# Edge counts of a graph layer: one-hots of source lane and joint key instead of whole sources, 50 targets at a time

### What is the reference?

```python
src = jax.random.randint(..., (20000,), 0, 1250)
dst = (1250 * jax.random.uniform(..., (20000,)) ** 2.0)      # low targets have more edges
_o = jnp.argsort(dst, stable=True); src = src[_o]; dst = dst[_o]
xn = _layernorm(x, axis=-1)
def sage_conv(x, src, dst, Wl, bl, Wr):
    summed = jax.ops.segment_sum(x[src], dst, num_segments=1250)
    cnt = jax.ops.segment_sum(jnp.ones((src.shape[0],)), dst, num_segments=1250)
    return (summed / jnp.maximum(cnt, 1.0)[:, None]) @ Wl.T + bl + x @ Wr.T
x = x + gnn(xn) + mix(xn)      # then an expert layer, a second graph layer and mix, a second expert layer
```

### What was edited?

A chunk's source is split into a tile (ten of them) and a lane (125), and the target and the source's tile are joined to one key, ten times the target plus the tile. For each chunk VectorE writes a one-hot of the lane (125 columns) and one of the key within the window (500 columns, 50 targets of 10 tiles), and one matmul adds their product into one bank. There are 25 windows of 50 targets, with four banks in turn, and 80 rows of 250 edges, two chunks each. The buffers of the one-hots are picked by a register. The first layer norm stands behind the fifth window; the second half of the 16-bit features is made by VectorE behind the last window. At the end of a window ScalarE copies the counts twice, once plainly for TensorE to take off and once, reordered, to the matrix. Scratch places and the window limits (for 25 windows) change with it; they are left out here.

```diff
@@ -23,8 +23,12 @@
 NT = N // NP
 KD = D // 128
 EC = 125
-CPR = 4
+CPR = 2
 ER = EDGES // (CPR * EC)
+WD = 50
+NW = N // WD
+HOTS = 4
+EARLY, ROOT_AT = 5, 4
 CH = [(0, 500), (500, 500), (1000, 250)]
 NC = len(CH)
 HEADS, HD = 8, 64
...
         h16 = H1[0:NP, 0:3100].bitcast(F16)
-        iota16 = h16[:, 0:N]
-        t16 = T1[0:NP, 3250:4628].bitcast(F16)
-        onesrc = [h16[:, N * (1 + b):N * (2 + b)] for b in range(2)] + [t16[:, N * b:N * (b + 1)] for b in range(2)]
-        onedst = [h16[:, N * 3 + 128 * b:N * 3 + 128 * b + NP] for b in range(2)] + [
-            t16[:, N * 2 + 128 * b:N * 2 + 128 * b + NP] for b in range(2)]
+        iota16 = h16[:, 0:WD * NT]
+        hot_lane = h16[:, 512:512 + 128 * HOTS].rearrange("p (b n) -> p b n", b=HOTS)[:, :, 0:NP]
+        hot_key = h16[:, 1024:1024 + 512 * HOTS].rearrange("p (b n) -> p b n", b=HOTS)[:, :, 0:WD * NT]
+        first16 = [h16[:, 3072 + 512 * b:3072 + 512 * b + WD * NT] for b in range(2)]
         zero16 = h16[:, 5376:5376 + 512]
         minus16 = h16[:, 5888:5888 + NP]
         one16 = h16[:, 6016:6017]
...
-        edge = H1[0:EC, 3100:3100 + 2 * CPR * ER].rearrange("p (a r) -> p a r", a=2 * CPR)
+        edge = H1[0:EC, 3100:3100 + 2 * CPR * ER].rearrange("p (a c) -> p a c", a=2)
+        tile_no, src_lane, key = (H1[0:EC, 3420 + 160 * i:3580 + 160 * i] for i in range(3))
...
-            for t in range(NT):
-                pool.wait_ge(x16_ready, t + 1)
-                b = xflat[0:NP, 4096 + 512 * (t % 2):4608 + 512 * (t % 2)]
-                if t >= 2:
-
-                    pool.wait_ge(x16_rest, t - 1)
-                nc.gpsimd.tensor_scalar(b, XN[0:NP, t, :], XSCALE, None, ALU.mult).then_inc(pstep, 1)
-                pool.wait_ge(pstep, t + 1)
-                nc.gpsimd.tensor_tensor(x16[1][:, t, :], b, x16[0][:, t, :], ALU.subtract).then_inc(x16_rest, 1)
-
...
-            def copy_window(w, to, counter):
-                for g in range(3):
-                    n4 = min(4, NT - 4 * g)
-                    nc.scalar.activation(to[:, 4 * g:4 * g + n4, w * NP:(w + 1) * NP],
-                                         psum[3 * (w % 2) + g][0:NP, 0:n4 * NP].rearrange("p (a n) -> p a n", n=NP),
-                                         ACT.Copy).then_inc(counter, 1)
-
-            roots(0)
-
-            act.wait_ge(xn_ready, NT)
-            for t in range(NT):
-                nc.scalar.activation(x16[0][:, t, :], XN[0:NP, t, :], ACT.Copy, scale=XSCALE).then_inc(x16_ready, 1)
-            for w in range(NT):
+            def copy_window(w, to):
+                return nc.scalar.activation(to[:, :, w * WD:(w + 1) * WD],
+                                            psum[w % 4][0:NP, 0:WD * NT].rearrange("p (n t) -> p t n", t=NT), ACT.Copy)
+
+            for w in range(NW):
+                if w == ROOT_AT:
+                    roots(0)
+                if EARLY + 2 <= w < EARLY + 2 + NT:
+                    t = w - EARLY - 2
+                    act.wait_ge(xn_ready, NT)
+                    nc.scalar.activation(x16[0][:, t, :], XN[0:NP, t, :], ACT.Copy, scale=XSCALE
+                                         ).then_inc(x16_ready, 1)
                 act.wait_ge(window_done, w + 1)
-                copy_window(w, atv, window_copied)
+                nc.scalar.activation(first16[w % 2], psum[w % 4][0:NP, 0:WD * NT], ACT.Copy).then_inc(window_copied, 1)
+                copy_window(w, atv).then_inc(window_copied, 1)
                 act.wait_ge(window_rest, w + 1)
-                copy_window(w, atl, rest_copied)
+                copy_window(w, atl).then_inc(rest_copied, 1)
             turned(0)
             act.wait_ge(L["cols"], 16)
             for a in range(2):
...
+            link(V.tensor_scalar(tile_no, edge[:, 0, :], float(NP), None, ALU.is_ge))
+            for t in range(2, NT):
+                link(V.scalar_tensor_tensor(out=tile_no, in0=edge[:, 0, :], scalar=float(NP * t), in1=tile_no,
+                                            op0=ALU.is_ge, op1=ALU.add))
+            V.scalar_tensor_tensor(out=src_lane, in0=tile_no, scalar=-float(NP), in1=edge[:, 0, :], op0=ALU.mult,
+                                   op1=ALU.add)
+            link(V.scalar_tensor_tensor(out=key, in0=edge[:, 1, :], scalar=float(NT), in1=tile_no, op0=ALU.mult,
+                                        op1=ALU.add))
             dve.wait_ge(lims_red, 1)
...
             V.tensor_copy(limi, limf).then_inc(lims_ready, 1)
-
-            norm(xraw, 1, wait_x=True)
-            normalize(xraw, XN)
-
             dve.wait_ge(lims_ready, 1)
+
             base = 0
             following = limits(dve, 0)
-            for w in range(NT):
+            for w in range(NW):
+                if w == EARLY:
+                    norm(xraw, 1, wait_x=True)
+                    normalize(xraw, XN)
                 lo, count = following
 
                 def make_row(i):
@@ -1005,18 +1010,25 @@
                     r = nc.s_assert_within(lo + i, 0, ER - 1)
                     for h in range(CPR):
                         dve.wait_ge(onehot_free, (base + i) * CPR + (h + 1))
-                        V.tensor_scalar(onesrc[h], iota16, edge[:, h, bass.ds(r, 1)], None, ALU.is_equal)
-                        V.tensor_scalar(onedst[h], iota16[:, w * NP:(w + 1) * NP], edge[:, CPR + h, bass.ds(r, 1)],
-                                        None, ALU.is_equal).then_inc(onehot_ready, 1)
+                        b = bass.ds(((base + i) % 2) * CPR + h, 1)
+                        c = bass.ds(r * CPR + h, 1)
+                        V.tensor_scalar(hot_lane[:, b, :].rearrange("p a n -> p (a n)"), iota16[:, 0:NP],
+                                        src_lane[:, c], None, ALU.is_equal)
+                        V.tensor_scalar(hot_key[:, b, :].rearrange("p a n -> p (a n)"), iota16,
+                                        float(w * WD * NT), key[:, c], ALU.add, ALU.is_equal).then_inc(onehot_ready, 1)
 
                 make_row(0)
-                if w < NT - 1:
+                if w < NW - 1:
 
                     following = limits(dve, w + 1)
                 with dve.Fori(1, count) as i:
                     make_row(i)
                 base = dve.snap(base + count)
 
+            for t in range(NT):
+                dve.wait_ge(x16_ready, t + 1)
+                V.scalar_tensor_tensor(out=x16[1][:, t, :], in0=XN[0:NP, t, :], scalar=XSCALE, in1=x16[0][:, t, :],
+                                       op0=ALU.mult, op1=ALU.subtract).then_inc(x16_rest, 1)
 
             for c, (c0, cn) in enumerate(CH):
                 p = take(dve, ("count", c))
...
-            pe.sem_inc(onehot_free, CPR)
+            pe.sem_inc(onehot_free, HOTS)
 
             def leave_rest(w):
 
-                pe.wait_ge(window_copied, 3 * (w + 1))
-                for g in range(3):
-                    n4 = min(4, NT - 4 * g)
-                    last = mm(psum[3 * (w % 2) + g][0:NP, 0:n4 * NP], minus16,
-                              atv[:, 4 * g:4 * g + n4, w * NP:(w + 1) * NP], start=False, stop=True,
-                              skip_group_check=True)
-                last.then_inc(window_rest, 1)
+                pe.wait_ge(window_copied, 2 * (w + 1))
+                mm(psum[w % 4][0:NP, 0:WD * NT], minus16, first16[w % 2], start=False, stop=True,
+                   skip_group_check=True).then_inc(window_rest, 1)
 
             base = 0
             following = row_count(pe, 0)
-            for w in range(NT):
+            for w in range(NW):
                 count = following
-                banks = [psum[3 * (w % 2) + g] for g in range(3)]
-                if w >= 2:
-                    pe.wait_ge(rest_copied, 3 * (w - 1))
-                for g in range(3):
-                    mm(banks[g][0:NP, 0:500], zero16[:, 0:NP], zero16[:, 0:500], start=True, stop=False,
-                       skip_group_check=True)
+                window = psum[w % 4][0:NP, 0:WD * NT]
+                if w >= 4:
+                    pe.wait_ge(rest_copied, w - 3)
+                mm(window, zero16[:, 0:NP], zero16[:, 0:WD * NT], start=True, stop=False, skip_group_check=True)
 
                 def add_row(row):
                     for h in range(CPR):
                         pe.wait_ge(onehot_ready, row * CPR + (h + 1))
-                        for t in range(NT):
-                            last = mm(banks[t // 4][0:NP, (t % 4) * NP:(t % 4 + 1) * NP],
-                                      onesrc[h][:, t * NP:(t + 1) * NP], onedst[h], start=False, stop=False,
-                                      skip_group_check=True)
-                        last.then_inc(onehot_free, 1)
+                        pe.sem_inc(hot_seen, 1)
+                        b = bass.ds((row % 2) * CPR + h, 1)
+                        mm(window, hot_lane[:, b, :].rearrange("p a n -> p (a n)"),
+                           hot_key[:, b, :].rearrange("p a n -> p (a n)"), start=False, stop=False,
```

(61 more changed lines are left out.)

### Where does the old version spend its time?

How to read it: one execution, slowest core, us unless ns; L and a number is a source line. 1 busy time by engine, 2 the same in 40 slices (tenths; PEclk the granted TensorE clock), 3 DMA queues, 4 the chain that set the end, 5 groups by cost and what they waited for, 6 DMA issues and landing times.

```text
span 1914.6 us, 29176 instructions
## 1 busy us (share of the span) xinstructions
PE 1616.2 (84%) x8229; PEld 924.7 (48%) x8230; DVE 978.0 (51%) x2730; ACT 275.5 (14%) x567; POOL 462.3 (24%) x324
## 2 busy tenths in 40 slices
PE   1899899999996792997998268988899899888986
PEld 0799565654445462545544234444444444444443
DVE  4998311022334565535747755554455555555544
ACT  0012100020001121101000011111111111111111
POOL 0600000000000350003210024444444444444444
PEclk9999889899995796998998579999999999999988
DMA  6000000100105345101001527776677897886664
GB/s 211 15 1 2 23 1 1 44 23 13 53 0 188 99 137 159 37 0 40 1 1 41 204 77 174 200 181 186 171 177 201 218 270 228 239 232 174 175 179 90
DMA packets 139051, 213.83 MB, mean 112 GB/s; under 512 B 10555, under 2 KB 80773, under 8 KB 138803
## 3 DMA queue, kind: packets, MB, share of 16 engines
q1 hardware_dynamic: 111956, 146.49, 22.9%
q0 software_dynamic: 27040, 66.60, 16.6%
HBM read 173.39 MB, written 40.71 MB: 112 GB/s over the span
## 4 chain that ended last, share of the span: by engine, by line
PE 52%; DMA 29%; DVE 7%; issue 7%; SPq 2%; POOL 1%; ACT 1%; POOLq 1%; DVEq 0%
DMA out<-T,W 21%; PE ps L1466 13%; PE ps L1398 7%; DMA T<-layer_norm_rows,W 6%; PE ps L1478 5%; PE ps L1631 5%; PE ps L1566 5%; PE ps L1550 4%; PE ps L1534 1%; PE ps L1445 1%; PE ps L1388 1%; DVE T L940 1%; PE ps L1430 1%; SPq L438 1%; DMA T<-in_x 1%
## 5 line engine op out<-in xcount | busy, mean ns | idle before, releaser
L1550 PE MATMUL ps<-AT,T 128*128 x872 | 393.9, 594 | 0.1
L606 POOL DMA_INDIRECT out<-T,W x108 | 205.3, 1901 | 403.4 <-DMA out<-T,W 239.0
L1550 PEld LDWEIGHTS ps<-AT,T 128*128 128x128 f32 x872 | 158.7, 192 | 157.7 <-issue 157.7
L1566 PE MATMUL ps<-AT,T 128*128 x432 | 224.5, 646 | 0.0
L583 POOL DMA_INDIRECT T<-layer_norm_rows,W x111 | 138.6, 1248 | 182.8 <-DVE W L923 148.7
L903 DVE TENSOR_TENSOR T<-W 125x1280 bf16<-125x1280 bf16 x112 | 167.1, 1492 | 0.1
L1534 PE MATMUL ps<-ident,T 128*128 128x128 f32 x504 | 84.5, 293 | 87.7 <-DMA T<-layer_norm_rows,W 80.8
L938 DVE CAST W<-W 128x1 uint32 x108 | 16.6, 154 | 245.7 <-PE ps L1566 203.1
L1534 PEld LDWEIGHTS ps<-ident,T 128*128 128x128 f32 x504 | 61.6, 148 | 162.6 <-DMA T<-layer_norm_rows,W 126.1
L1466 PE MATMUL ps<-W,XNT 128*125 128x512 f32 x320 | 139.4, 592 | 0.2 <-DVE XNT L1266 0.2
L1398 PE MATMUL ps<-AT,T 125*128 125x500 f16 (+1 forms) x480 | 98.5, 366 | 12.9 <-issue 11.5
(11 more groups left out here) (329 smaller groups left out, 2217.2 us busy)
## 6 DMA issues: line engine op xcount, KB each, us to landing
AT<-in_w SPq DMA_DIRECT2D x192, 512.0 KB
layer_norm_rows<-XN SPq DMA_DIRECT2D x20, 250.0 KB
W<-in_w1e SPq DMA_DIRECT2D x8, 512.0 KB, 4.4
W<-in_w2e SPq DMA_DIRECT2D x8, 512.0 KB, 5.5
T<-in_x SPq DMA_DIRECT2D x10, 250.0 KB
X<-in_x SPq DMA_DIRECT2D x10, 250.0 KB
XN<-expert_rows SPq DMA_DIRECT2D x10, 250.0 KB
out<-X SPq DMA_DIRECT2D x10, 250.0 KB
```

The lines of the kernel that those rows point to most:

```text
L606: nc.gpsimd.indirect_dma_start(out=m.sums, out_offset=bass.IndirectOffsetOnAxis(ap=m.idxs[j], axis=0), in_=ysb[j], in_offset=None, compute ...
L1550: last = mm(p, xt_[j][:, k * 128:(k + 1) * 128], weights(e, k * m.width, m.width), start=(m.gated and k == 0), stop=(k == KD - 1))
L1566: last = mm(psum[B_Y[j]][:, :], htb[j][:, c * 128:(c + 1) * 128], weights(e, KD * m.width + c * D, D), start=(c == 0), stop=(c == 1))
```

### How long did it take before?

| what | value |
|---|---|
| time, median of 3 runs | 1916.14 us (1909.35 to 1921.4) |
| span of the profiled execution | 1914.6 us |
| TensorE busy | 1616.2 us (84%) |
| TensorE loading weights | 924.7 us (48%) |
| VectorE busy | 978.0 us (51%) |
| GpSimd busy | 462.3 us (24%) |
| ScalarE busy | 275.5 us (14%) |
| ten count matmuls a chunk, L1631 | 1960 instructions |

### What happened to the run time?

Change in run time: +2.6%.

The changed kernel takes 1960.6 us (median of 5 runs, 1956.46 to 1975.73) against 1914.45 us: a ratio of 1.0261 with an interval of 1.0225 to 1.0298, so slower. The profiled execution is the longest of the five, 1975.73 us, with a span of 1973.9 us.

The account below looks back on a forecast made before the run. Edge stage bound by VectorE and TensorE in turn, TensorE no longer after the change; 18.5 + 208 x 0.5 + 25 x 0.8 + 14 + 3.5 gives stage end 160 us against 197.6, 37 us less: kernel 1879 us, range 1858 to 1903.

Parts of the forecast that it names:

- Ten matmuls become one, so TensorE no longer binds: Edge stage, each chunk: one matmul of 500 columns, about 0.21 us, replaces ten, so TensorE stops setting the pace.
- Its price of 0.21 us a matmul: Edge stage, TensorE: cost of one 500-column matmul, taken from the count products, 60 in 12.43 us.
- The pair of one-hots needs 0.42 us, by the pitches of the wider ones: Edge stage, VectorE: a chunk's new one-hot pair takes about 0.42 us, from pitches of 0.46 and 0.16 us.
- 0.5 us a chunk with the register arithmetic: Edge stage: a chunk's pair with an allowance for added register arithmetic takes 0.5 us, over 208 chunks.
- 0.8 us for each of 25 turns: Edge stage, change from window to window: an allowance of 0.8 us for each of 25 turns.
- The stage starts near 18.5 us instead of 45.7, at the price of a normalisation of 14 us inside it, and ends with a tail of 3.5 us: Edge stage: starts when limits are ready, about 18.5 us; normalisation inside costs about 14 us; a 3.5 us tail follows.
- The strongest way to the other side: 0.8 us a chunk, stage end near 202 us: Edge stage: dynamic addresses, semaphore increment and copy waits make chunks 0.8 us, turns included; kernel about 1921 us.

### Why was the prediction wrong?

The change was forecast to save 37 us (1879 us) and lost 46 (1960.6 us, ratio 1.0261). **The main cause is the work of VectorE's sequencer in registers.** The changed kernel picks the one-hot buffers by a register, in short rows of two chunks. Register instructions run one after another; with bounds, loads and branches they take 118.0 us from the first to the last one-hot, and 47.6 us before. With rows of four chunks, and the same chunks, rows and windows in each run, the edge stage ended at 187.99 us with fixed buffers, at 250.01 us with picks on both engines, and at 249.62 us with a pick on VectorE alone. With the picks taken out of the changed kernel, at the price of two buffers instead of four, it took 1916.3 us, 1.0028 of the time before.

- *Ten matmuls become one, so TensorE no longer binds.* Right: with the matmul cut to a quarter of its columns the stage ended at 240.57 us instead of 241.45 us. The waits that the profile put down to TensorE were not its doing. Its price of 0.21 us a matmul, though, was the mean of sixty count products and fits 500 columns at the higher clock by luck: twenty of the sixty have 250 columns, and eight at the start came 0.41 to 0.42 us apart. Back to back in the new stage, matmuls of 500 columns came 0.42 us apart.
- *The pair of one-hots needs 0.42 us, by the pitches of the wider ones.* Right for the engine: with fixed buffers the pair took 0.43 us in the first 55 us and 0.42 us behind them.
- *0.5 us a chunk with the register arithmetic.* This is the step that failed, a term mis-sized by treating registers as a small addition to engine time. They are a second, serial stream that must fit under the engine's work. Before, two instructions of 57 ns a chunk on the one-hots' lines ran under 0.62 us of one-hots. After, two of 82 ns, one of 93 and one of 40 (medians), with those of the wait and the loop, had to run under 0.42 us and didn't fit. The chunk took 0.60 us inside a row, and 0.54 us stood bare in each row of two, so 0.87 us a chunk in such rows and 0.79 us on average over the stage.
- *0.8 us for each of 25 turns.* Mis-sized too, and for the same reason: two loads of limits and the loop's start stood bare for 1.6 to 2.0 us, with no one-hots queued to hide them, 38 us in all where 20 were allowed. Chunks and turns together were forecast at 124 us and took 202.6 us (215.8 us from the first to the last one-hot, less the normalisation): 79 of the 81 us by which the stage ended later than the forecast 160 us.
- *The stage starts near 18.5 us instead of 45.7, at the price of a normalisation of 14 us inside it, and ends with a tail of 3.5 us.* Near enough: it started at 21.23 us, 2.7 us later, of which 1.73 us, the loading of the first limits into registers, was not in the sum; the normalisation took 13.2 us (100.41 to 113.57), and the tail from the last one-hot, 236.99 to 241.45 us, 4.5 us.
- *The strongest way to the other side: 0.8 us a chunk, stage end near 202 us.* The right mechanism (dynamic addresses), but with the turns spread into that price it fell 39 us short.

The picks were not all that kept the forecast out of reach. With fixed buffers and rows of four chunks the kernel took 1903.5 us (0.9939), and VectorE still stood for 35.5 us of the stage, 1.2 to 1.5 us at a turn; waits for the release of a buffer were 2.4 us at most, the rest is loads, bounds and the loop. With two fixed buffers in rows of two it stood for 67.4 us, some 17 of them for a buffer: a row took 1.23 us, 0.29 us of it bare, where the buffer was free in time, and 1.42 to 1.55 us elsewhere. That register *work* rather than register *addresses* is what costs was shown: added arithmetic with every output at a fixed address made a row of four chunks with fixed buffers 3.41 us long instead of 1.94 us and ended the stage at 267.19 us, 79.2 us later, where register instructions were added for some 78 us (an estimate: 63.5 us of their own and 30 ns from each of 476 to the next).

In the traces register instructions never overlapped each other, but they did overlap one-hots that had been issued: behind the normalisation, with a lead, pairs picked by registers came 0.42 us apart, until the lead was spent and they fell back to 0.60 us. The Trainium skill, page "Advanced Engine Details and Errata", section "Sequencer Loop", says that the sequencer pushes engine instructions into a queue and executes control instructions itself. The trace agrees: no two of the changed kernel's 1518 register instructions in the stage overlap, and one-hots that were queued ran 0.42 us apart beside them.

### What carries over to other kernels?

When work per instruction shrinks, count the register instructions, waits and branches that go with each instruction in the loop, and add them as a second timeline: VectorE's sequencer worked them off one by one (29 to 138 ns each in a row of the changed kernel, most of them some 30 ns apart), and the loop took the longer of the two. Pick rotating buffers by a position that is known when the code is built, and give a row enough engine work to cover its loop and its next limits. A wait that the profile puts down to the other engine is tested by making that engine faster: here a matmul of a quarter of the columns left the gap at 0.54 us.

### What did the runs show of the hardware that was not expected?

- In the changed kernel TensorE ran most of the stage at the lower of its two levels (1.2 GHz): two 500-column matmuls back to back started 0.42 us apart (at 55.37 and 55.79 us, and at 218.10 and 218.52 us), where the later 500-column count products came 0.21 us apart. The view of the granted clock reads 0.60 from 116 to 241 us; it also reads 1.00 from 21 to 100 us, but the trace has no record of the clock before 123.3 us, and the matmuls at 55 us show the lower level. TensorE had been waiting in every row. It cost the stage 0.9 us at most, which is what a matmul cut to a quarter of its columns gave back, and some 0.6 us behind it: the first eleven count products came 0.4 us apart, eight in the kernel before, and the sixty took 13.04 us instead of 12.43.
- A loop's end is dear for short bodies: on VectorE the branch itself is 56 ns, but the next instruction began 194 ns after the branch started (63.703 to 63.897 us), and 0.89 us passed from the start of a row's last one-hot to that of the next row's first.
